# The second tile's choice of memory rows beside the second attention; two row sums and a fourth slot of gathers in the last normalisation

## The edit

The choice of rows is split: the ranking for the dense heads, with the subtraction "apart" in front, is a step list of its own. Before the main block now run choosing(0), ranking(0) and choosing(1); the ranking of tile 1 stays in the slots. All of it but the last few steps is again cut into 16 parts in the second attention. The similarities of tile 1 lie in `probT` and `ob` instead of `sims`. The scaling and sums of slots 0 and 1 move from the head of the main block to the end of the norm block "n5", and POOL gathers slot 3 (the fourth) inside that block; it waits for the sum of slot 0, whose buffer it fills.

```diff
--- before.py
+++ after.py
@@ -542,7 +542,7 @@
                     ending(dve)
 
         def norm_block(name, c, src, affines, add_to=None, load=(), transpose=True, fetch=None, arrived=None,
-                       beside=None, sq=None, tp=None, pairs=range(TILES // 16)):
+                       beside=None, sq=None, tp=None, closing=None, pairs=range(TILES // 16)):
 
 
 
@@ -642,6 +642,8 @@
                     for k, g in enumerate(groups):
                         act.wait_ge(s_tr, groups0 + k + 1)
                         nc.scalar.activation(xT[0:D, g * CH:(g + 1) * CH], tp[g % 2][0:D, :], ACT.Copy).then_inc(s_cp, 1)
+                if closing:
+                    closing(act)
 
             if transpose:
                 @block.tensor
@@ -993,7 +995,7 @@
         self.number = {at: n for n, at in enumerate(self.slots)}
         self.gathered = [at for at in self.slots if at[1] < gather_heads(at[0])]
         self.turn = {at: g for g, at in enumerate(self.gathered)}
-        self.early = self.choosing(0)
+        self.early = self.choosing(0) + self.ranking(0) + self.choosing(1)
         self.late = self.steps()
         self.wide, self.narrow, self.part, self.unit, self.chunk = {}, {}, {}, {}, {}
         self.chunks = []
@@ -1042,7 +1044,10 @@
         steps += [("choose", t, part) for part in range(5)]
         steps += [("less", t), ("weigh", t)]
         steps += [("rows", t, half, part) for half in range(2) for part in range(3)]
-        return steps + [("ranks", t, part) for part in range(1 + 2 * dense_heads(t))]
+        return steps
+
+    def ranking(self, t):
+        return [("apart", t)] + [("ranks", t, part) for part in range(1 + 2 * dense_heads(t))]
 
     def gathers(self, t):
 
@@ -1070,12 +1075,10 @@
                 end = begin - 2
                 start = max(free, end - 7)
                 free = end + 1
-                todo = self.choosing(t)
+                todo = (self.choosing(t) if t > 1 else []) + self.ranking(t)
                 for k, step in enumerate(todo):
                     beside[start + k * (end + 1 - start) // len(todo)].append(step)
         out = list(beside[-1])
-        for g in range(AHEAD):
-            out += [("scale", g, 0), ("scale", g, 1), ("mix", g)]
         out += [("keys", 0)]
         pending, summing = [], []
 
@@ -1281,6 +1284,10 @@
     def side(chunk):
 
         return slice(chunk % 2 * D, chunk % 2 * D + D)
+
+    def similarity(t, piece):
+
+        return (probT[:, 2 * CH:3 * CH], ob)[piece] if t == 1 else sims[piece]
 
     def tokens(t):
         return xT[0:D, t * P:(t + 1) * P]
@@ -1462,9 +1469,9 @@
                 t, v = at[0], plan.narrow[here]
                 for k in range(2):
                     act.wait_ge(s_tp, v + k + 1)
-                    if t > 0:
+                    if t > 1:
                         act.wait_ge(s_top, 2 * (t - 1) + k + 1)
-                    nc.scalar.activation(sims[k][:, :], tp[(v + k) % 2][:, :], ACT.Copy).then_inc(s_tpc, 1)
+                    nc.scalar.activation(similarity(t, k)[:, :], tp[(v + k) % 2][:, :], ACT.Copy).then_inc(s_tpc, 1)
             elif step == "weigh":
                 act.wait_ge(s_diff, at[0] + 1)
                 nc.scalar.activation(beste[:, :, :], bestd[:, :, :], ACT.Exp).then_inc(s_wexp, 1)
@@ -1569,36 +1576,37 @@
         link.n = links["n"]
 
         def halves(t, piece, part):
-            rows = [(4 * piece + m // 2, m % 2, sims[piece][:, m * NK:(m + 1) * NK], left[:, m, :]) for m in range(HEADS)]
+            rows = [(4 * piece + m // 2, m % 2, similarity(t, piece)[:, m * NK:(m + 1) * NK], left[:, m, :]) for m in range(HEADS)]
             if part == 0:
                 dve.wait_ge(s_tpc, plan.narrow["similar", t] + piece + 1)
             link.wait()
+            if part == 3 and piece == 0:
+                nc.vector.tensor_copy(mark[:, 1:2], headrow[:, 0, 0:1]).then_inc(s_top, 1)
             for hd, p, src, rest in rows:
                 if part == 0:
                     link.mark(nc.vector.max(top[:, hd, p, 0:8], src))
                 elif part == 1:
                     link.mark(nc.vector.match_replace(rest, top[:, hd, p, 0:8], src, LOWEST))
                 elif part == 2:
-                    last = nc.vector.max_index(topi[:, hd, p, 0:8], top[:, hd, p, 0:8], src)
+                    link.mark(nc.vector.max_index(topi[:, hd, p, 0:8], top[:, hd, p, 0:8], src))
                 elif part == 3:
                     link.mark(nc.vector.max(top[:, hd, p, 8:16], rest))
                 else:
                     link.mark(nc.vector.max_index(topi[:, hd, p, 8:16], top[:, hd, p, 8:16], rest))
-            if part == 2:
-                if piece == 1:
-                    ng, nd = gather_heads(t), dense_heads(t)
-                    m = (ng - 4) * 2 * NK
-                    last = nc.vector.tensor_tensor(less[:, 0:nd, :, :].rearrange("p i a k -> p (i a) k"),
-                                                   sims[1][:, m:2 * 4 * NK].rearrange("p (m k) -> p m k", k=NK),
-                                                   top[:, ng:HEADS, :, 0].rearrange("p i a -> p (i a)").unsqueeze(2)
-                                                   .to_broadcast([P, 2 * nd, NK]), ALU.subtract)
-                last.then_inc(s_top, 1)
+
+        def apart(t):
+            ng, nd = gather_heads(t), dense_heads(t)
+            m = (ng - 4) * 2 * NK
+            link.wait()
+            nc.vector.tensor_tensor(less[:, 0:nd, :, :].rearrange("p i a k -> p (i a) k"),
+                                    similarity(t, 1)[:, m:2 * 4 * NK].rearrange("p (m k) -> p m k", k=NK),
+                                    top[:, ng:HEADS, :, 0].rearrange("p i a -> p (i a)").unsqueeze(2)
+                                    .to_broadcast([P, 2 * nd, NK]), ALU.subtract).then_inc(s_top, 1)
 
         def candidates(t, part):
             ng = gather_heads(t)
             link.wait()
             if part == 0:
-                dve.wait_ge(s_top, 2 * (t + 1))
                 link.mark(nc.vector.tensor_copy(key0[:, :, :], topi[:, :, 0, :]))
                 link.mark(nc.vector.scalar_tensor_tensor(key1[:, :, :], topi[:, :, 1, :], float(NK), headrow[:, :, :],
                                                          ALU.mult, ALU.add))
@@ -1665,12 +1673,13 @@
                     link.mark(nc.vector.tensor_reduce(row[t % 3][:, hs, r:r + H8], to, AX.X, ALU.max))
             if part == 2:
                 link.wait()
-                nc.vector.tensor_copy(mark[:, 0:1], top[:, 0, 0, 0:1]).then_inc(s_row, 1)
+                nc.vector.tensor_copy(mark[:, 0:1], headrow[:, 0, 0:1]).then_inc(s_row, 1)
 
         def ranks(t, part):
             ds, nd = slice(gather_heads(t), HEADS), dense_heads(t)
             link.wait()
             if part == 0:
+                dve.wait_ge(s_top, 2 * (t + 1))
                 link(nc.vector.tensor_scalar(chosen[:, 0:nd, :], cand[:, ds, :], LOWEST, None, ALU.is_equal))
                 at = 0
                 for a, na, nb in PAIRS:
@@ -1693,7 +1702,7 @@
                                                      ALU.is_lt, ALU.mult))
             if part == 2 * nd:
                 link.wait()
-                nc.vector.tensor_copy(mark[:, 1:2], top[:, 0, 0, 0:1]).then_inc(s_rank, 1)
+                nc.vector.tensor_copy(mark[:, 1:2], headrow[:, 0, 0:1]).then_inc(s_rank, 1)
 
         for step, *at in steps:
             here = (step, *at)
@@ -1710,6 +1719,8 @@
                 normalise(at[0])
             elif step == "rows":
                 find_rows(*at)
+            elif step == "apart":
+                apart(*at)
             elif step == "ranks":
                 ranks(*at)
             elif step == "split":
@@ -1763,36 +1774,39 @@
                 nc.vector.tensor_tensor(h[:, t, :], gainedrow[:, :], h[:, t, :], ALU.add).then_inc(s_res, 1)
         links["n"] = link.n
 
+    alike = [step for step in plan.early if step[0] == "similar"]
+    last = [("weigh", 0), ("less", 1), ("weigh", 1)]
+    first = [step for step in plan.early if step not in alike + last]
+    ahead = [(step, g, *half) for g in range(AHEAD) for step, half in (("scale", (0,)), ("scale", (1,)), ("mix", ()))]
+
     def fold(pe):
         for m in range(HEADS * 2):
-            last = nc.tensor.matmul(S[0:D, m * NK:(m + 1) * NK], pwd[:, m, :], pkd[:, m, :], start=True, stop=True)
-        last.then_inc(s_m, 1)
+            ins = nc.tensor.matmul(S[0:D, m * NK:(m + 1) * NK], pwd[:, m, :], pkd[:, m, :], start=True, stop=True)
+        ins.then_inc(s_m, 1)
         pe.wait_ge(s_mc, 1)
-        tensor_program(pe, plan.early[0:1])
-        pe.wait_ge(s_tpc, 2)
+        tensor_program(pe, alike)
+        pe.wait_ge(s_tpc, 4)
 
     def fold_out(act):
         act.wait_ge(s_m, 1)
         nc.scalar.activation(msim[:, :], S[0:D, 0:2 * CH], ACT.Copy).then_inc(s_mc, 1)
-        scalar_program(act, plan.early[0:1])
-
-    first = [step for step in plan.early if step[0] not in ("similar", "weigh")]
-    parts = BT
```

(12 more changed lines are left out.)

## The computation

```python
h = h + attention_relu(layernorm(h))          # causal, relu(q k^T) / row count
x = layernorm(h)
# memory, per token and each of 8 heads:
sim = x @ (Wq_pk, pk_keys)                    # 2 halves x 64 keys
scores, idx = top_k(sim, 16)                  # of each half
index = idx0[:, None] + 64 * idx1[None, :]    # 256 candidates
score = scores0[:, None] + scores1[None, :]
best, at = top_k(score, 16)
w = softmax(best);  ind = index[at] + head * 4096
k = sum(w * keys_table[ind]);  v = sum(w * values_table[ind])
h = h + causal_softmax_attention(q, k, v) @ Wo
```

## The kernel as it stood

| | |
|---|---|
| Time, median of 3 runs | 4544.54 us (4539.91 to 4545.27) |
| Profiled execution | 4550.55 us, its span 4548.8 us |
| Busy share of the span | PE 77%, DVE 68%, POOL 64%, ACT 53% |
| Chain that ended last | POOL 29%, PE 17%, DVE 16%, issue 12%, ACT 7% |
| L1301 POOL gather | x2816, 983 ns each; idle before 1100.5 us, of it 850.1 "issue" |
| L1730 DVE, one for each unit | x768, 594 ns each |

### One profiled run, no edit

One profiled execution on the slowest core, in us unless ns is written; L12 is line 12 of the kernel. 1 busy time (PEld: TensorE's weight loads), 2 busy tenths in 40 slices (PEclk: granted clock), 3 DMA queues, 4 the chain that ended last, 5 costly groups with the idle time before them and its releaser, 6 DMA issues.

```text
span 4548.8 us, 69481 instructions
## 1 busy us (share of the span) xinstructions
PE 3492.9 (77%) x22028; PEld 2573.0 (57%) x22028; DVE 3086.9 (68%) x10397; ACT 2432.0 (53%) x6552; POOL 2905.3 (64%) x2938
## 2 busy tenths in 40 slices
PE   2992388577788887778888887888888777778788
PEld 1552266355555666556666665555566655556666
DVE  3334224778878888777777777777888877777742
ACT  2551222454555566556566665555566655556665
POOL 2002333556767777777777777777677777777773
PEclk9995687788889999898899999888999998989997
DMA  4000200334444444434433334444444344343331
GB/s 50 1 1 8 34 7 24 83 102 113 106 105 112 113 102 94 85 89 85 85 84 90 87 97 114 110 107 109 106 107 111 93 88 85 83 86 89 84 86 28
DMA packets 244590, 369.08 MB, mean 81 GB/s; under 512 B 63168, under 2 KB 164160, under 8 KB 244096
## 3 DMA queue, kind: packets, MB, share of 16 engines
q0 software_dynamic: 93184, 187.88, 22.4%
q1 hardware_dynamic: 151040, 176.76, 12.7%
HBM read 359.12 MB, written 5.31 MB: 80 GB/s over the span
## 4 chain that ended last, share of the span: by engine, by line
POOL 29%; PE 17%; DVE 16%; issue 12%; ACT 7%; DMA 1%; ACTq 0%; POOLq 0%; SPq 0%; DVEq 0%
POOL rowbuf L1301 29%; ACT rowbuf L1511 4%; PE dense L1376 4%; DVE acc L1737 4%; PE mix L1434 4%; DVE grown L1730 3%; DVE nearest L1691 2%; PE S L1357 1%; PE S L1408 1%; ACT grown L1492 1%; PE S L1359 1%; PE S L1361 1%; PE S L1360 1%; ACT probT L1544 1%; DVE found L1688 1%
## 5 line engine op out<-in xcount | busy, mean ns | idle before, releaser
L1301 POOL DMA_INDIRECT rowbuf<-in_memory,row x2816 | 2768.8, 983 | 1100.5 <-issue 850.1
L1730 DVE SCALAR_TENSOR_TENSOR grown<-S,grown 128x384 f32<-128x384 f32 (+1 forms) x768 | 456.1, 594 | 716.9 <-ACT grown L1492 715.9
L1511 ACT ACTIVATE rowbuf<-rowbuf,mixw 128x128 f32<-128x128 f32 x2816 | 858.9, 393 | 140.5 <-DMA rowbuf<-in_memory,row 138.7
L1376 PE MATMUL dense<-xn,grown 128*128 128x128 f32 x5120 | 813.4, 304 | 131.2 <-DVE grown L1730 128.2
L1376 PEld LDWEIGHTS dense<-xn,grown 128*128 128x128 f32 x5120 | 738.6, 216 | 192.4 <-DVE grown L1730 120.1
L1492 ACT ACTIVATE grown<-S 128x384 f32<-128x384 f32 (+1 forms) x768 | 395.5, 520 | 670.9 <-PE S L1361 669.5
L1434 PE MATMUL mix<-vals,probT 128*128 128x64 f32 x4352 | 585.2, 283 | 122.9 <-ACT probT L1544 122.5
L1737 DVE TENSOR_REDUCE acc<-rowbuf 128x128 f32<-128x2048 f32 x176 | 645.1, 3665 | 46.6 <-ACT rowbuf L1511 46.2
L1408 PE MATMUL S<-keys,qh 64*128 64x512 f32 (+3 forms) x1280 | 429.7, 632 | 293.0 <-DVE grown L1730 288.8
L1434 PEld LDWEIGHTS mix<-vals,probT 128*128 128x128 f32 x4352 | 544.5, 198 | 185.7 <-ACT probT L1544 185.7
L1544 ACT ACTIVATE probT<-tp 128x512 f32<-128x512 f32 (+3 forms) x640 | 322.3, 532 | 188.4 <-PE tp L1426 187.7
(11 more groups left out here) (290 smaller groups left out, 4969.9 us busy)
## 6 DMA issues: line engine op xcount, KB each, us to landing
xn<-in_memory SPq DMA_DIRECT2D x256, 384.0 KB
xn<-in_memory SPq DMA_DIRECT2D x128, 512.0 KB
rowbuf<-in_memory,row POOLq DMA_INDIRECT x2816
slots_in<-xT SPq DMA_DIRECT2D x2, 640.0 KB, 7.1
xe<-slots_in SPq DMA_DIRECT2D x2, 640.0 KB, 4.8
slots_out<-ye SPq DMA_DIRECT2D x8, 160.0 KB, 1.8
w<-in_L_ffn_w SPq DMA_DIRECT2D x2, 512.0 KB, 6.2
out<-h SPq DMA_DIRECT2D x32, 32.0 KB
```

Of the source, the lines that this page charges most:

```text
L1301: pool.indirect_dma_start(rowbuf[g % RING][:, m, :], None, A["memory"], bass.IndirectOffsetOnAxis(ap=row[t % 3][:, hd, m:m + 1], axis=0)). ...
L1376: last = nc.tensor.matmul(dense[:, i * W:(i + 1) * W], grown[u % 2][:, (m * ND + i) * P:(m * ND + i + 1) * P], table(n)[:, i, j % (2 * UJ) ...
L1511: last = nc.scalar.activation(rows, rows, ACT.Copy, scale=mixw[t % 3][:, hd, m:m + 1])
L1730: nc.vector.scalar_tensor_tensor(to, S[:, b:b + wide], TOPK + 0.5, to, ALU.is_gt, ALU.mult).then_inc(s_widec, 1)
```

## Forecast, written ahead of the run

DVE was taken to bound slots 0 and 1, with PE and its round trips setting the pace after the change. -20 + 16 - 4 + 29 - 8 = +13, 15 with the weighing of two tiles, gave 4560 us, range 4541 to 4577.

## On the chip

Run time went up by 1.8%.

| | median | range of the runs |
|---|---|---|
| before | 4544.83 us | 4539.91 to 4545.27 (4 runs) |
| with the change | 4624.27 us | 4611.13 to 4642.46 (4 runs) |

The ratio is 1.0176, 95% interval 1.0154 to 1.0198: 80 us slower, 64 us above the forecast and far outside its range. The profiled execution of the changed kernel has a span of 4640.7 us; it is the slowest of its four runs, 18 us above their median, so differences read from its trace come out larger than those of the medians.

A forecast was written before the change was run, and what follows sets the result against it.

The forecast's parts named there:

- nothing behind the first tiles was touched: Main block from 1600 us on: nothing of it is touched by the change, so no cost was counted there.
- a plain shift of the end: Second attention, norm and first slots: their summed change, 15 us, moves the kernel's end by as much.
- The gain in slots 0 and 1: First slots of the main block: 27 to 31 us of choosing go, PE then sets the pace, 20 us off.
- The attention: Second attention: takes in the DVE work moved from the slots, 20 us more, before about 4 less for POOL.
- the slack: Second attention: DVE has only about 6 us free, at 746 to 752 and a little before.
- The higher clock in the attention's tail: PE at 782 to 788 us: more gaps before may keep full speed, worth up to 12 us, counted as 4.
- POOL no longer held the attention's end: End of second attention: POOL has its first rows ready earlier and no longer ends the block, about 4 us less.
- The norm: Norm block: scaling, sum and 16 gathers in a row add 29 us; the main block's head gives 8 back.
- the local sum: Attention, norm and first slots together: -20 + 16 - 4 + 29 - 8 = +13, with the weighing of two tiles 15 us.

## Looking back

### Why the prediction was wrong

**The main cause of the result was not in the sum at all: one more entry in the list of steps of every tile.** The prediction said that nothing behind the first tiles was touched, so that its sum was a plain shift of the end. But the change makes the subtraction a step of its own for all tiles, and a program spreads the steps by their number over eight slots, so that the places of others (the slots in which they stand) change. An empty step put into the kernel before at that place, with no instruction in it, took 4615.80 us against 4549.14 (ratio 1.0166, 1.0118 to 1.0214); the whole change with every step of tiles 2 and up back in its old slot took 4568.42 us where the change takes 4624.27. So most of the 80 us come from the places: 67 and 56 us by the medians of the two comparisons, 76 and 51 by their ratios. They are lost in tiles 2 to 7 and 16 to 23, the ones with three dense heads. Three steps of nearly every such tile go one slot ahead, and two of its slots, in which DVE has a row sum and no room, now hold five steps for four. One such slot went from 12.66 us with DVE busy 12.13 to 13.95 with DVE busy 13.75, at full clock both times; another from 11.96 us with DVE busy 11.93 to 14.78 with 14.41, its clock 0.88 for 1.00, while the next lost 2.38 us of DVE work and became only 0.90 us shorter. Work that changes slots at the same total costs time as soon as one of the two slots is full and the other is held by something else.

**Part of this cost comes by TensorE's clock.** By the clock's records the granted clock was 0.50, which is 1.2 GHz, for 1072 us of the kernel before (mean clock over the span 0.882), 1202 with the change (0.871), 1199 with the empty step and 1074 with the old places restored. The runs of one kernel differ in this as well, and so give its price: in the 21 runs of the kernel before on one chip the mean clock went from 0.877 to 0.892 and the time from 4565.26 to 4525.49 us, by a fitted line 3.0 us for each 0.001. The four runs with the empty step had 0.870 to 0.875, on average 0.012 less than those 21. By this estimate 36 of its 67 us go with the lower clock and some 30 stay at an equal one. A fit of the times of single tiles in the seven traces gives 0.3 us for each us at the half clock, and 3.0 us for the new places in each of the 14 tiles with three dense heads, 42 us in all; in tiles 8 to 15 and 24 to 31, where six steps move, the places come out at no cost (-0.1 and -0.4 us a tile). So roughly half of the loss, 30 to 42 us, is the places at an equal clock, and the rest comes with a lower clock. The empty step is the only edit of its kernel, so the moved steps bring the lower clock too, but by which gaps in PE's work is not shown.

**The gain in slots 0 and 1 was right.** Forecast 20 us, because PE would take over where DVE had been full. The lag behind the kernel before shrank from 61.9 us at the scores of slot 0 to 42.4 at those of slot 3, 19.5 us, and PE's share of these slots rose from 12.82 to 16.49 of 20 us.

**The attention was mis-sized: forecast 20 us longer, measured 37.** The step that failed is the slack. The prediction took 6 us of DVE idle time in the attention as room for new work, and counted 20 us where the 27 to 31 us of moved work less those 6 would have been 21 to 25. Windows from the first diagonal block of a group of four to that of the next (the fourth to the last product block; the columns are us, then the busy us of PE, PEld, DVE, ACT and POOL with their instructions, the granted clock, the DMA share and GB/s), before and then after:

```profile
705.60:719.40 13.80, 9.09 (x17) 3.53 (x16) 13.43 (x112) 2.39 (x4) 0.00 (x0) 0.70 0.00 1
719.40:733.00 13.60, 12.83 (x45) 7.04 (x45) 10.80 (x86) 4.78 (x8) 0.00 (x0) 0.93 0.00 1
733.00:752.90 19.90, 19.90 (x97) 13.21 (x97) 12.73 (x46) 7.76 (x13) 7.73 (x8) 1.00 0.09 24
752.90:770.60 17.70, 12.95 (x107) 12.34 (x106) 16.73 (x30) 0.59 (x1) 13.74 (x14) 0.86 0.20 49
```

```profile
717.40:737.30 19.90, 9.58 (x17) 3.52 (x16) 19.49 (x164) 2.39 (x4) 0.00 (x0) 0.66 0.00 1
737.30:760.20 22.90, 15.70 (x45) 7.59 (x45) 19.30 (x85) 4.78 (x8) 7.99 (x8) 0.78 0.08 20
760.20:791.70 31.50, 23.22 (x97) 14.01 (x96) 25.22 (x132) 7.76 (x13) 24.11 (x25) 0.84 0.21 53
791.70:814.60 22.90, 12.87 (x106) 12.27 (x105) 21.91 (x117) 0.59 (x1) 15.74 (x16) 0.79 0.17 47
```

DVE's work grows by 6.1, 8.5, 12.5 and 5.2 us, and the groups by 6.1, 9.3, 11.6 and 5.2: all of it, 32 us. Even the third group, in which PE was busy 19.90 of 19.90 us, grew by 11.6. In it and in the second the granted clock fell too (0.84 for 1.00, 0.78 for 0.93) and PE was busy some 3 us longer, so those two are not DVE's alone. The chosen steps stand between the masking of one diagonal block and the next, PE needs those blocks and the masking of its banks to go on, and DVE then waits for PE as before. Its waits in that attention show it, before and then after (engine and line, what it waited for: total, times, longest):

```profile
DVE keys L526 <- PE S L413: 11.5, 2, 8.8
DVE vals L526 <- PE S L413: 7.2, 2, 7.0
```

```profile
DVE keys L526 <- PE S L413: 12.1, 2, 8.9
DVE vals L526 <- PE S L413: 5.8, 1, 5.8
```

18.7 us of waiting became 17.9; 8.8 and 8.9 of them lie ahead of the first block, and in the four groups DVE was idle 11.3 us in all before and 11.3 after. None of it was used: the idle time was one leg of a chain that goes to and fro between the two engines, no room. Another 5 us, by which the first masked block comes later than the opening's first product does, come from the opening, which now holds two more products and their copies ahead of everything; the prediction had left them out. The Trainium skill says in "DVE: scalar operands, raw-bit mode, write accounting and state across instructions", section "5. Flops that outlive an instruction", that "The DVE's queue is one in-order queue"; by that rule a step put ahead of a mask delays the mask, and the trace agrees, with 32.2 us longer for 32.2 us more DVE work.

**The higher clock in the attention's tail did not come.** 4 us were counted for it. The last products took 24.8 us before and 24.9 after, at 0.50 both times, although PE had had more gaps before them. That level shows in the chain of waits of the changed kernel too, where the products of 384 columns at 896 us, with a clock of 0.50, follow each other by 0.32 us:

```profile
896.11 0.32 PE S L1366
896.43 0.32 PE S L1367
896.75 0.32 PE S L1368
```

The Trainium skill, "TensorE: Matmul & The Clock Gate", section "Part 1: The HAM clock gate", has back-to-back products start N / 1.2 GHz apart at the lower clock. Worked out from it, an estimate, that is 320 ns for 384 columns, and the trace agrees.

**POOL no longer held the attention's end, as forecast.** 4 us were counted; the gap between the attention's last addition and the norm fell from 7.4 to 2.5 us, 4.9 us.

**The norm was right in mechanism and size.** Forecast was 29 us longer for scaling, sum and 16 gathers in a row before the block can end, 8 us given back at the head of the main block, so 21. With only this part put into the kernel before, the scores of slot 3 came 23.3 us later, and the whole took 4558.97 us, 10 more than before by the medians (ratio 1.0041, 1.0013 to 1.0070). The gathers of the fourth slot start behind the first sum and take 16 times about 1.2 us, and in this time nothing else runs but the second row sum.

So the local sum misses by 21 us: 12 of the attention (6 of slack that was none, the rest DVE work counted too low), 5 of the opening, 4 of the clock. It would have given 36 instead of 15, and 4580 instead of 4560 us. Not all of these 36 us need reach the end, so the step "a plain shift of the end" is open here as well: with the old places restored the trace was 33.8 us behind at the end of tile 1 and 17.2 at the end, and the time was 19 us longer by the medians (ratio 1.0064, 1.0032 to 1.0097, which is 15 to 44 us). What is left up to the 4624 measured is the step "nothing behind is touched". The local part alone is slower too, so the direction does not hang on that step; but most of the 80 us were not foreseen.

### What to carry to other kernels

Where a program places work by its count, compare the generated order of every stage, not the diff's own neighbourhood: one entry more in a list of 34, which moved three steps by one slot, cost 67 us of 4549 with no instruction added. Before idle time of an engine is booked as room, ask what ends it: if it is an engine that itself waits for the first one, new work there goes through in full. A prefetch put into a block that ends at a barrier is paid in full at that place if it can only start behind that block's last result (23 us here, of which 10 were left at the end by the medians).

### What the runs showed that was not expected

The time at the half clock went with the order of the program: 1064, 1072, 1074 and 1108 us in the four kernels with the old places, 1199 and 1202 in the two with the new ones, 1145 with the new places and, in 22 slots, the first dense unit ahead of the first choosing step, while PE's instructions are the same 22028 in all. Its price can be read where the program is the same. Tiles 18 and 19 have one order in the four kernels with the old places, and it lasted from end to end:

| kernel | tiles 18 and 19, us | of it at the half clock, us |
|---|---|---|
| before | 223.5 | 81.9 |
| before, with only the norm block's part of the change | 223.5 | 81.9 |
| before, with only the choice of tile 1 moved into the attention | 215.4 | 61.4 |
| the change, with the steps of tiles 2 and up in their old slots | 210.7 | 44.4 |
| with the change | 221.7 | 58.0 |
| before, with an empty step in each list | 224.6 | 68.3 |
| the same, with the unit ahead of the step | 225.0 | 68.3 |

The first four lie within about 1 us of a line with 0.34 us for each us at the half clock. The last three lie some 6 us above it, which is the new places of two tiles.

A stretch that no edit touched, from the start to the second attention's opening, took 681.4 to 692.3 us in the seven traces, so a difference of some 10 us between two single traces says nothing here until that offset is taken off.
